# GpSimd's product split around four half tiles of scatters, beside layer 0's experts

## What was changed

Instead of whole tiles, the scatters of layer 0 are counted in half tiles, seven in every step. A step on GpSimd issues the first half of the product, four half tiles, the second half of the product, and three half tiles. Before, a step did both halves and then three or four whole tiles.

```diff
+def halves_of(b):
+
+    u = 7 * (b - T_FIRST) - 3 * FR
+    return range(min(max(u, 0), FR * NF), min(max(u + 7, 0), FR * NF))
...
-            def scatter_outputs(layer, f):
-                G = layer * NF + f
+            def scatter_half(layer, u):
+
+                G, r = layer * NF + u // FR, u % FR
                 pool.wait_ge(s_yev, G + 1)
-                for r in range(FR):
-                    pool.indirect_dma_start(
...
+                pool.indirect_dma_start(
+                    y_d[layer], bass.IndirectOffsetOnAxis(ap=yidx[:, G % 4, r:r + 1], axis=0),
+                    ys[:, G % 4, r * D:(r + 1) * D], None).then_inc(s_ysc[G % 4], 16)
 
             scatter(0)
             for b in range(OWN - 1, LAST_STEP + 1):
-                late = [f - 3 for f in tiles_of(b) if f >= 3]
+                late = halves_of(b)
                 if b + 1 < NPAIR:
                     pool.wait_ge(s_qkv, 2 * (b + 1) + 2)
                     pool.wait_ge(s_sub, b + 1)
-                    for t in range(2):
-                        qk_product(pool, b + 1, t).then_inc(s_pp, 1)
-                for f in late:
-                    scatter_outputs(0, f)
-            for f in range(NF - 3, NF):
-                scatter_outputs(0, f)
+                    qk_product(pool, b + 1, 0).then_inc(s_pp, 1)
+                for u in late[0:4]:
+                    scatter_half(0, u)
+                if b + 1 < NPAIR:
+                    qk_product(pool, b + 1, 1).then_inc(s_pp, 1)
+                for u in late[4:7]:
+                    scatter_half(0, u)
+            for u in range(halves_of(LAST_STEP + 1).start, FR * NF):
+                scatter_half(0, u)
 
             scatter(1)
-            for f in range(NF):
-                scatter_outputs(1, f)
+            for u in range(FR * NF):
+                scatter_half(1, u)
```

More of the change, by code:

```diff
@@ L481, in scatter @@
                             XN[:, j, :], None).then_inc(s_sc, 16)
-            def scatter_outputs(layer, f):
-                G = layer * NF + f
+            def scatter_half(layer, u):
+                G, r = layer * NF + u // FR, u % FR
                 pool.wait_ge(s_yev, G + 1)
-                for r in range(FR):
-                    pool.indirect_dma_start(
-                        y_d[layer], bass.IndirectOffsetOnAxis(ap=yidx[:, G % 4, r:r + 1], axis=0),
-                        ys[:, G % 4, r * D:(r + 1) * D], None).then_inc(s_ysc[G % 4], 16)
+                pool.indirect_dma_start(
+                    y_d[layer], bass.IndirectOffsetOnAxis(ap=yidx[:, G % 4, r:r + 1], axis=0),
+                    ys[:, G % 4, r * D:(r + 1) * D], None).then_inc(s_ysc[G % 4], 16)
             scatter(0)
             for b in range(OWN - 1, LAST_STEP + 1):
-                late = [f - 3 for f in tiles_of(b) if f >= 3]
+                late = halves_of(b)
                 if b + 1 < NPAIR:
```

## The program it belongs to

```python
# attention, layer 0: for each token, 16 heads of 8 values against each other
att = jnp.einsum('bthd,btgd->bthg', q, k) / jnp.sqrt(jnp.float32(Dh))
att = jax.nn.softmax(att, axis=-1)
out = jnp.einsum('bthg,btgd->bthd', att, v)
...
# experts, layer 0: top 2 of 8
h = jax.nn.gelu(jnp.einsum('bpd,dm->bpm', x, W_in[e]) + b_in[e], approximate=False)
y = jnp.einsum('bpm,md->bpd', h, W_out[e]) + b_out[e]
out = out + combine[..., e, None] * y
...
x = x + _L0_attn_ref(xn, ...) + _L0_ffn_ref(xn, ...)
xn = _layernorm(x, axis=-1)
x = x + _L1_attn_ref(xn, ...) + _L1_ffn_ref(xn, ...)
```

## Where the time went without the edit

| | us |
|---|---|
| time, median of 3 (lowest to highest) | 1370.39 (1368.43 to 1377.51) |
| the profiled execution's own time | 1370.05 |
| its span | 1368.2 |
| PE busy | 1039.8 (76%) |
| DVE busy | 739.7 (54%) |
| POOL busy | 734.3 (54%) |
| ACT busy | 599.2 (44%) |
| POOL, scatters of expert outputs (284, mean 0.986) | 279.9 |
| POOL, products (42, mean 4.516) | 188.7 |
| in the stretch 440 to 540 us: PE, DVE, POOL, ACT busy | 86.82, 86.14, 83.93, 70.89 |

### Its profile

How to read it: one execution, slowest core, us unless ns; L and a number is a source line. 1 busy time by engine, 2 the same in 40 slices (tenths; PEclk the granted TensorE clock), 3 DMA queues, 4 the chain that set the end, 5 groups by cost and what they waited for, 6 DMA issues and landing times.

```text
span 1368.2 us, 19053 instructions
## 1 busy us (share of the span) xinstructions
PE 1039.8 (76%) x6498; PEld 878.0 (64%) x6498; DVE 739.7 (54%) x947; ACT 599.2 (44%) x1558; POOL 734.3 (54%) x623
## 2 busy tenths in 40 slices
PE   5553277779889888889713673898889899999986
PEld 4421033357778777777612672797888888888875
DVE  7744399999798888888797660311113110000008
ACT  1200011147677766767606671300005666666651
POOL 4067566328878888888810036466542454454440
PEclk9776588899999999999955895998999999999998
DMA  9812233404445444445235021297975866666649
GB/s 302 330 42 88 73 117 113 144 24 151 137 151 159 156 154 158 154 151 161 80 134 215 32 80 45 64 290 235 295 242 181 288 205 191 199 201 196 199 161 311
DMA packets 120245, 226.02 MB, mean 165 GB/s; under 512 B 16962, under 2 KB 80406, under 8 KB 118103
## 3 DMA queue, kind: packets, MB, share of 16 engines
q1 hardware_dynamic: 102164, 188.45, 42.6%
q0 software_dynamic: 17600, 35.71, 7.2%
q10 hardware_dynamic: 386, 0.66, 0.2%
HBM read 157.33 MB, written 67.42 MB: 164 GB/s over the span
## 4 chain that ended last, share of the span: by engine, by line
PE 45%; DVE 16%; ACT 9%; another core or an unknown queue 9%; issue 9%; DMA 9%; POOL 3%; SPq 1%; POOLq 0%; ACTq 0%; DVEq 0%
PE ps L766 13%; PE ps L779 13%; DMA FF<-sorted_x 5%; PE ps L807 5%; PE ps L908 3%; DVE BG L1156 2%; PE ps L910 2%; DVE BG L1145 2%; POOL BG L287 2%; DVE BG L1113 2%; PE ps L755 2%; ACT xg L623 2%; PE ps L724 2%; ACT FF L554 2%
## 5 line engine op out<-in xcount | busy, mean ns | idle before, releaser
L487 POOL DMA_INDIRECT y_tok<-FF,yidx x284 | 279.9, 986 | 213.5 <-ACT FF L554 151.0
L479 POOL DMA_INDIRECT sorted_x<-XN,idx x256 | 246.2, 962 | 132.6 <-issue 81.2
L779 PE MATMUL ps<-FF 128*128 128x128 f32 x2272 | 283.4, 279 | 0.0
L779 PEld LDWEIGHTS ps<-FF 128*128 128x128 f32 x2272 | 271.4, 196 | 16.2 <-issue 4.8
L766 PE MATMUL ps<-FF 128*128 128x256 f32 x1136 | 272.5, 383 | 0.0
L544 ACT ACTIVATE FF<-ps,FF 128x256 f32<-128x256 f32 x568 | 232.0, 473 | 41.3 <-PE ps L766 36.5
L287 POOL TENSOR_TENSOR BG<-TPB 128x2048 f32<-128x2048 f32 x42 | 188.7, 4516 | 64.9 <-DVE BG L1131 45.1
L766 PEld LDWEIGHTS ps<-FF 128*128 128x128 f32 x1136 | 207.2, 192 | 22.9
L807 PE MATMUL ps<-BG,cst 128*128 128x512 f32 x176 | 103.9, 757 | 87.5 <-DVE BG L1113 73.6
L1145 DVE TENSOR_TENSOR BG<-ps,TPB 128x1024 f32<-128x1024 f32 x128 | 147.5, 1215 | 0.0
L1156 DVE TENSOR_REDUCE BG<-BG 128x256 f32<-128x4096 f32 x32 | 141.0, 4407 | 0.0
(11 more groups left out here) (199 smaller groups left out, 1481.3 us busy)
## 6 DMA issues: line engine op xcount, KB each, us to landing
FF<-in_moe SPq DMA_DIRECT2D x142, 514.0 KB
TPB<-in_kpad SPq DMA_DIRECT2D x22, 1024.0 KB
sorted_x<-TPB SPq DMA_DIRECT2D x36, 520.0 KB, 4.6
FF<-sorted_x SPq DMA_DIRECT2D x142, 130.0 KB
BG<-y_tok SPq DMA_DIRECT2D x16, 1024.0 KB, 6.5
FF<-in_kpad SPq DMA_DIRECT2D x10, 1024.0 KB
y_tok<-FF,yidx POOLq DMA_INDIRECT x284
xt_d<-BG SPq DMA_DIRECT2D x16, 256.0 KB, 3.7
```

What stands on the lines that cost most here:

```text
L479: pool.indirect_dma_start(sorted_x[layer], bass.IndirectOffsetOnAxis(ap=idx[:, k, j:j + 1], axis=0), XN[:, j, :], None).then_inc(s_sc, 16)
L487: pool.indirect_dma_start(y_d[layer], bass.IndirectOffsetOnAxis(ap=yidx[:, G % 4, r:r + 1], axis=0), ys[:, G % 4, r * D:(r + 1) * D], None ...
L779: t = pe.matmul(psY[:, r * P:(r + 1) * P], hT[:, G % 2, m, r * P:(r + 1) * P], wc[:, G % 4, HID + m * D:HID + (m + 1) * D], start=False, s ...
```

## A guess before measuring

The prediction took a ring between GpSimd and VectorE in layer 0's experts as the bound, 20.0 us a step. It added 19 us for 19 steps and 3 us for longer steps and a late VectorE: 1392 us, range 1380 to 1402.

## On the chip

Change in run time: +1.8%.

| | before | after |
|---|---|---|
| time, median of 10 (lowest to highest), us | 1367.82 (1362.64 to 1377.51) | 1391.72 (1387.76 to 1403.70) |
| ratio, 95% interval | | 1.0181 (1.0147 to 1.0216) |
| the profiled execution's own time, us | 1370.05 | 1395.14 |
| its span, us | 1368.2 | 1393.3 |
| TensorE busy, us | 1039.8 | 1049.9 |

A forecast was written before the change was run, and what follows sets the result against it.

The forecast's parts named there:

- The ring: GpSimd and VectorE, layer 0's experts: product 9.0, four scatters 5.0, scores 5.85, handing over about 0.2; 20.0 us a step.
- handing over: Between GpSimd and VectorE in the ring of layer 0's experts: about 0.2 us a step.
- The cost of 19 steps: Stage of layer 0's experts: each step grows by 1.0 us, in 19 steps 19 us.
- What filled a step before: GpSimd, layer 0's experts: its own work, some 19.0 us with eight scatters; seven a step cut it to 17.8 us.
- The 3 us added for longer steps and a late VectorE: Layer 0's experts: 3 us added for steps already longer than the ring for other reasons and VectorE arriving late in some.
- its way from the subtract to the next scores: VectorE, layer 0's experts: 14.3 us with a wait in it, only just fitting beside 14.0 us of split product.
- Scatters behind the second half are hidden: GpSimd, layer 0's experts: the three scatters behind the product's second half, 3.8 us, hide under VectorE's scores.
- The other side: Product wait mostly hidden, even seven scatters pay: step 17.8 to 18.3 us, about 1352 us; over 1% faster given 0.07.

## Review

### Why the prediction was right, and where it was off

The main cause: four scatters of 1.27 us between the halves of the product lie inside a ring of product, scores and subtract. They lengthen it from about 15.2 us (the sum of its rows without them) to 20.2 us, past the 18.98 us that a step took before. Letting the product start a step earlier, with the scatters left between the halves, cut that ring and took the kernel from 1391.7 to 1356.8 us; two scatters fewer there gave 1353.2 us and a step of 17.79 us, two more gave 1451.1 us and 22.58 us. Splitting the product around two whole tiles, without seven scatters in every step, took 1392.3 us; seven in every step with the product whole took 1376.0 us, no different from the kernel before beside it (1373.9).

**The ring.** The forecast was that the product with four scatters inside, scores and handing over make a step of 20.0 us. The step measured 20.22 us. The 0.2 us missed are a handing over. The forecast had 0.2 us for both of them; measured were 0.22 us from the product to the sum and 0.16 us from the subtract to the next product. The first of them is long because VectorE's multiply (128x256, 4.4 us in place of 0.42) is held until the second half of the product ends: in the kernel with six scatters between, whose multiply ran free, the sum started after 0.03 us.

**The cost of 19 steps.** Forecast 19 us, measured 19 x 1.24 = 23.5 us (20.22 against 18.98). This term was mis-sized: 1.0 us a step came from a ring of 20.0 us, and from 18.99 us before, where the rows give 18.98.

**What filled a step before.** The forecast was that GpSimd itself does, busy for 19.0 us with eight scatters, and that seven a step cut this to 17.8 us. But only about half of the steps had eight scatters and the others six, so over all of them it was seven already. Nine of 20 products waited 19.6 us in all for ScalarE's copy of queries and keys, eight of the nine behind six scatters. This step of the forecast was wrong; the sum did not suffer, as it used the measured step of the kernel before.

**The 3 us added for longer steps and a late VectorE.** Neither happened; that these 3 us stood in for other costs is luck. Steps that were longer before, such as 22.0 us from 346.31 to 368.28 us, became shorter, since all steps now have the ring's length. VectorE was never late. The forecast took its way from the subtract to the next scores for 14.3 us, which would only just fit beside the split product, but 3.76 us of them were a wait for TensorE. In the kernel after the same way to the start of the last multiply is 10.0 us (538.49 to 548.51), 4 us before the second half ends. What the forecast did not see was the first step: its one scatter waits for tile 0, between the halves, and the step takes 5.0 us more.

**The sum of the stage.** In the two profiled executions: 0.9 us until the first product, 5.0 in the first step, 23.5 in the 19 others and 0.3 behind them are the 29.7 us by which VectorE begins later to add the experts' outputs. The executions differ by 25.1 us in the end (1395.14 against 1370.05). The difference shrinks in layer 1, from 28.7 us at its routing to 27.4 behind the convolutions and 24.8 at the residual; the change leaves the order of layer 1's scatters as it was, and why is open. It is no fixed gain: between the same two points, with whole tiles and the product split, the difference to the kernel before shrank by 4.4 us (21.9 to 17.5), and with the multiply moved it grew by 4.8 us (36.5 to 41.3). The forecast added 22 us, to a kernel before of 1370.4 us; the medians of ten differ by 23.9 us, from 1367.8 us. So it came out close, at 1392 against 1391.7 us, through errors that nearly cancel: 4.5 us too little in the steps, 5.0 for the first step unseen and 1.2 ahead of and behind the steps, against 3 us added for reasons that weren't there, about 5 that layer 1 gave back, and a kernel before that was 2.6 us faster. The mechanism was right, and that the time was met to 0.3 us is luck.

**Scatters behind the second half are hidden.** Right: GpSimd waits 2.52 us for the subtract after its last scatter.

**The other side.** The strongest way to a faster kernel was named as a step of 17.8 to 18.3 us, by seven scatters in every step, and about 1352 us. Such a step exists only where the ring is no longer the limit: with two scatters between the halves it was 17.79 us and the kernel took 1353.2 us. But seven a step alone, with the product whole, gave nothing (a ratio of 1.0011, a step of 19.27 us), since nine products then waited 27.1 us for ScalarE. So the forecast named a real gain that the ring blocks, and it put down to the even seven what they alone do not give. Whether they matter at all beside a split around two scatters no run shows.

**VectorE's busy time** was not forecast: 739.7 to 816.3 us. It looks like the cause and isn't. With the multiply moved behind the next sum, where nothing holds it, the step grew to 20.46 us, and with two scatters between VectorE showed as busy as in the change (99.44 and 99.48 of 100 us) in a kernel that took 1353.2 us.

### What to carry to other kernels

Before putting work between two halves of an operation, ask who waits for the second half and whether the next first half waits for that one: in a closed ring each item costs in full, behind the second half it may be free. How many items fit is read from the ring's slack; here it was 18.98 less 15.2 us, by this estimate just short of three scatters of 1.27 us, and of the numbers tried two fitted and four did not. And test a full engine before believing it: one instruction that takes ten times what its size costs elsewhere in the trace is standing, not working.

### What the runs showed of the hardware

VectorE's multiply of 128x256 with both inputs in SBUF took 0.42 us alone, and as much beside a scatter that GpSimd issued (at 503.90 us in the kernel with six scatters between). It took 4.4 us (19 of them from 310 to 700 us, mean 4421 ns) where it began some 0.4 us into GpSimd's product of 4.5 us, and 2.0 us where it began some 2.8 us into it, in the kernel with two scatters between. In both it ended 0.3 us after the product. One began 0.65 us before the row of the product and took 5.44 us. VectorE's sums of 128x4096, with one input in SBUF, took 4.40 to 4.42 us with and without a product beside them: in the kernel whose product starts a step earlier, one of 4.41 us ran beside the product for its last 1.85 us (506.50 and 509.06 us are their starts). The multiplies with one input in PSUM took 1.21 us each beside the first half of the product.

The Trainium skill, page "SBUF — State Buffer", section "Who interferes with whom", says that a VectorE instruction with two inputs in SBUF contends with a GpSimd instruction that reads SBUF, and that one with a single SBUF input outside the two-port modes doesn't. The traces agree on both, with 0.42 against 4.4 us for the first and 4.41 us unchanged for the second.

The subtract, the other operation with two inputs in SBUF, was held as well once the product started earlier: 2.48 instead of 0.69 us. The products themselves kept their 4.48 to 4.55 us in the kernel after and 4.50 to 4.54 us beside the held subtracts.
